# One weight load moved ahead of two others in the opening of an eight-core attention chain

### Which function is being tuned?

```python
# two layers of cross attention (16 heads of 128, 256 keys and one learned key), then an MLP of 1024
for layer in (1, 2):
    h = layer_norm(x)
    qh, kh, vh = h @ wq + bq, ctx @ wk + bk, ctx @ wv + bv      # split into 16 heads of 128
    kh, vh = concat(kh, bias_k), concat(vh, bias_v)
    x = x + softmax(qh @ kh.T / sqrt(128)) @ vh @ wo + bo
x = x + gelu(layer_norm(x) @ w_fc1 + b_fc1) @ w_fc2 + b_fc2
# then grouped attention: 32 query heads of 8, 8 key heads, its own weights and norm
x = layer_norm(x + grouped_attention(x, ctx) @ Wo + bo) * gamma + beta
```

### What does the change do?

Three of SyncE's loads change place; no wait, buffer or other engine's program is changed. The output weights of group 1 are now issued ahead of the key and value weights of job 4 and the query weights of group 3, where they stood behind them. The group mask (`gmask`, 2 KB, read only in the grouped attention at the end) moves from behind the output weights of group 2 to behind the grouped weights `gw`. What `load_wo(1)` waits for: nothing, as its ring place is new.

```diff
             sp.dma_start(wkv[0][:, half:NPKV], wkv_d[3][:, half:NPKV]).then_inc(wkv_in[0], 16)
+            load_wo(1)
             load_wkv(RAW_KV + 1)
             load_wq(RAW_KV)
-            for G in range(1, RAW_QO):
-                load_wo(G)
-
-            sp.dma_start(gmask[:, :], gmask_d).then_inc(gmask_in, 16)
+            load_wo(2)
             for J in range(RAW_KV + 2, 12):
...
             sp.dma_start(gw[:, :], gw_d).then_inc(gw_in, 16)
+            sp.dma_start(gmask[:, :], gmask_d).then_inc(gmask_in, 16)
             load_wkv(12)
```

### What did one profiled run look like?

One profiled execution on the slowest core, in us unless ns is written; L12 is line 12 of the kernel. 1 busy time (PEld: TensorE's weight loads), 2 busy tenths in 40 slices (PEclk: granted clock), 3 DMA queues, 4 the chain that ended last, 5 costly groups with the idle time before them and its releaser, 6 DMA issues.

```text
span 157.6 us, 3631 instructions; the slowest of 8 cores (156.8 to 157.6 us)
## 1 busy us (share of the span) xinstructions
PE 147.9 (94%) x1248; PEld 136.5 (87%) x1248; DVE 104.0 (66%) x327; ACT 104.9 (67%) x289; POOL 79.9 (51%) x85
## 2 busy tenths in 40 slices
PE   6899997999999999999999999999999999699990
PEld 5589996999999989999998999999998998476750
DVE  0377976878758777375669677977733018999953
ACT  3346858695685958516574987687428757999930
POOL 4235652471643738965449375990006999900001
PEclk9999999999999999999999999999999999999999
DMA  5999999998784859980993335099300000000000
GB/s 146 225 304 331 326 324 344 309 332 234 235 255 121 294 149 296 268 254 14 200 335 106 125 92 163 15 195 289 121 4 0 0 0 2 2 4 0 4 0 33
DMA packets 8946, 25.42 MB, mean 161 GB/s; under 512 B 1120, under 2 KB 1376, under 8 KB 8672
## 3 DMA queue, kind: packets, MB, share of 16 engines
q1 hardware_dynamic: 8928, 25.19, 53.5%
HBM read 25.05 MB, written 0.13 MB: 160 GB/s over the span
## 4 chain that ended last, share of the span: by engine, by line
PE 64%; ACT 11%; DMA 11%; DVE 5%; issue 3%; SPq 2%; POOL 2%; POOLq 0%; ACTq 0%; DVEq 0%
PE Ob L1093 8%; DMA wqo_ring<-wo_dram 6%; PE Qb L1056 6%; DMA wkv_ring<-wkv_dram 5%; ACT wqo_ring L711 5%; PE PTb L1079 4%; PE Kb L998 3%; PE Vb L998 3%; PE Kb L999 3%; PE Kb L1000 3%; PE Vb L1000 3%; PE Vb L999 3%; PE Wb L998 2%; PE Sb L998 2%; PE Wb L1000 2%
## 5 line engine op out<-in xcount | busy, mean ns | idle before, releaser
L416 POOL TENSOR_TENSOR wkvl<-wkv_ring,wkvh 128x1024 fp32r<-128x1024 f32 (+1 forms) x15 | 32.3, 2156 | 37.9 <-ACT wkvh L568 34.3
L605 ACT ACTIVATE prob<-Sb,nmax 128x257 f32<-128x257 f32 x32 | 14.9, 472 | 11.4 <-DVE nmax L751 11.1
L547 ACT ACTIVATE keys_hi<-Kb 128x512 fp32r<-128x512 f32 x16 | 9.6, 601 | 14.8 <-PE Kb L1000 12.3
L1093 PE MATMUL Ob<-PT,values 128*128 128x128 f32 x124 | 16.9, 278 | 1.5 <-ACT PT L613 1.4
L998 PE MATMUL Vb<-wkvh,cTl 128*128 128x256 f32 x60 | 17.9, 298 | 0.0
L998 PE MATMUL Kb<-cTh,wkvl 128*128 128x256 f32 x60 | 17.4, 291 | 0.1
L1093 PEld LDWEIGHTS Ob<-PT,values 128*128 128x128 f32 x124 | 15.1, 192 | 2.3 <-ACT PT L613 2.1
L1056 PE MATMUL Qb<-hT,wqo_ring 128*128 128x128 f32 x128 | 16.9, 275 | 0.0
L999 PE MATMUL Kb<-cTl,wkvh 128*128 128x256 f32 x60 | 16.9, 281 | 0.0
L1000 PE MATMUL Kb<-cTh,wkvh 128*128 128x256 f32 x60 | 16.8, 280 | 0.0
L999 PE MATMUL Vb<-wkvl,cTh 128*128 128x256 f32 x60 | 16.8, 280 | 0.0
(11 more groups left out here) (203 smaller groups left out, 441.8 us busy)
## 6 DMA issues: line engine op xcount, KB each, us to landing
wkv_ring<-wkv_dram SPq DMA_DIRECT2D x12, 768.0 KB, 6.8
wqo_ring<-wq_dram SPq DMA_DIRECT2D x16, 256.0 KB, 6.6
wqo_ring<-wo_dram SPq DMA_DIRECT2D x16, 256.0 KB, 6.3
wkv_ring<-w_dram SPq DMA_DIRECT2D x2, 1024.0 KB, 9.2
wkv_ring<-wkv_dram SPq DMA_DIRECT2D x7, 256.0 KB, 7.7
wkv_ring<-wkv_dram SPq DMA_DIRECT2D x2, 512.0 KB, 7.7
rows<-rows_dram SPq DMA_DIRECT2D x1, 704.0 KB, 9.3
gw<-gw_dram SPq DMA_DIRECT2D x1, 640.0 KB, 7.8
```

The lines of the kernel that those rows point to most:

```text
L416: pool.tensor_tensor(wkvl[i][:, part], wkv[J % RAW_KV][:, part], wkvh[i][:, part].bitcast(F32), ALU.subtract).then_inc(wkv_lo, 1)
L605: act.activation(prob[:, h, :], Sb[h][:, 0:T1], ACT.Exp, bias=nmax[:, h:h + 1], accum_out=sums[:, h:h + 1]).then_inc(exp_done, 1)
L1093: ins = pe.matmul(out, values[:, G % RING, t, h * K:(h + 1) * K], PT[G % 2][:, h, t, :], start=(t == 0), stop=(t == TC - 1))
```

### What were the times without the change?

| | |
|---|---|
| profiled execution, its time | 159.41 us |
| its span, slowest core (core 0) | 157.6 us |
| TensorE (PE) busy | 147.9 us, 94% |
| VectorE, ScalarE, GpSimd busy | 104.0, 104.9, 79.9 us |
| granted TensorE clock, eight cores | 0.993 to 1.000 |
| DMA moved, mean over the span | 25.42 MB, 161 GB/s |

### What did the forecast say?

The prediction took the loads to bound the kernel where the change acts, through the output weights of group 1. Minus 1.13 us for the stall plus 0 to 0.3 for new waits, about minus 1.0, gave 158.5 us, range 157.8 to 159.4.

### Did it help?

The kernel now needs 0.57% less time.

The kernel after takes 158.64 us (median of 25 runs; 24 runs of the kernel before gave 159.60 us): ratio 0.9943, 95% interval 0.9928 to 0.9958, or 0.91 us of 159.60. All ratios here leave out the executions that a lower clock on one die made longer. The forecast of 158.5 us, range 157.8 to 159.4, holds it. The span of the slowest core went from 157.6 to 156.8 us, and the page's chain that ended last now gives TensorE 75% and DMA 4%, where it gave 64% and 11%. Lines of the file behind the change count one less than before (L613 is now L612).

What follows compares the result with a forecast made beforehand.

Steps and rivals of the forecast that it cites:

- The weights land near 21 us, before ScalarE is free at about 22.5.: Output weights of group 1: issued at about 12.5 us instead of 15.25, with 1 MB less ahead, some 3 us earlier.
- Job 4 lands later by about 0.8 us.: Key and value weights of job 4: 256 KB later, about 0.8 us, which ScalarE should hardly feel.
- Minus 1.13 us for the stall, plus 0 to 0.3 us of small waits.: TensorE's stall before the sum over the values goes, 1.13 us; new small waits cost 0 to 0.3; about minus 1.0.
- A stall taken out there should reach the end.: Behind the sum over the values at 26.91 us the chain is TensorE's own work, so the saving should reach the end.
- Query weights 3 come last, about 24.3 us, wanted at 24.72; if late, the stall is back in another place.: Query weights of group 3, last of four loads: if they or job 4 land 1.5 us later, about 160.0 us.
- The mask's place is worth nothing that I can see: Moving the group mask's load gains nothing, as the mask is read near the end only.

### Why was the prediction right?

**The main cause, and what shows it.** In the kernel before, the output weights of group 1, issued behind job 4 (key and value weights, 768 KB) and the query weights of group 3, landed at 24.29 us on the slowest core. ScalarE, which runs its program in order, waited 1.78 us for them in front of the copy of the turned probabilities, and TensorE stalled 1.13 us for that copy. Issued ahead of those two they land at 19.9 us on the slowest core after, no core waits for them, and the time falls by 0.91 us (ratio 0.9943, 0.9928 to 0.9958). Three kernels timed on another chip, which granted the full clock in this stretch, bear it out from three sides. With the weights alone moved forward, and the mask left, the ratio was 0.9879 (0.9807 to 0.9951). With every load left in place and only ScalarE's copy of these weights put behind that of the probabilities (and VectorE's subtraction for them one group later), it was 0.9885 (0.9826 to 0.9943). With the weights 256 KB further back, TensorE stalled on all eight cores and the ratio was 1.0088 (1.0028 to 1.0148) (in five of the six executions behind that ratio the clock of single cores fell as well). By the Trainium skill, TensorE: Matmul & The Clock Gate, section Architectural detail: the array is 16× 32×32, not 1× 128×128, ScalarE's queue is strictly first in, first out; the second of these runs agrees, as a change of the order on ScalarE alone, with VectorE following it, was worth as much as moving the load.

**"The weights land near 21 us, before ScalarE is free at about 22.5."** Right. They were issued at 12.40 and landed at 19.9 us on the slowest core, 1 us earlier than estimated; ScalarE took them at 22.95 on the slowest core, without a wait.

**"Job 4 lands later by about 0.8 us."** Mis-sized. It took 7.5 us from an issue at 14.17 on core 0 before, and 9.1 us from 14.07 after, so 21.7 became 23.2 us, 1.5 us later. Core 0 is the worst case: from issue to landing this load took 7.1 us before and 8.2 us after in the mean of the eight cores, 1.1 us more. ScalarE wanted it at 23.20 on core 0, so there is no margin left there, but no wait either. The outcome did not suffer from it.

**"Minus 1.13 us for the stall, plus 0 to 0.3 us of small waits."** The total, about minus 1.0, was near the measured minus 0.91, but the reason for the difference was not a new wait. The 1.13 us was the stall of one core. Two others of the eight stalled 0.46 and 0.58 us, one lost about 0.2 us and four nothing, and the kernel's time is that of its slowest core. From the opening to the queries of group 4 core 0 took 23.90 us before, where a core without a stall takes 22.6, so its span lost 1.3 us, more than the 1.13 us of the stall. After the change another core sets the time, the one whose opening (the first transposes of the normalized input) began latest, at 9.20 us against 8.42 on core 0. Its span is 156.8, and 157.6 minus 156.8 is 0.8 us. What is won is the distance from the worst stalled core to the next limit, not the stall. That the sum came out so near is in part luck: the stall was counted too small and its worth for the whole kernel too large. One execution of each kernel was traced, so this split is an estimate.

**"A stall taken out there should reach the end."** Right. From the queries of group 4 to the end every core takes 125.0 to 125.3 us, before and after.

**"Query weights 3 come last, about 24.3 us, wanted at 24.72; if late, the stall is back in another place."** The place was right, the chance small. In the kernel after they came on core 0 at 14.44 + 9.6 = 24.0 us, TensorE began at 24.54, and no core waited. With the weights alone moved forward, on the other chip, one core of eight got them at 25.7 us, 10.9 us after their issue, and TensorE waited 0.65 us. So the change may have traded a stall that three cores had for one that now and then falls on one.

**"The mask's place is worth nothing that I can see."** Not contradicted: moving the weights alone already gave a gain of that size (ratio 0.9879), and with the mask alone moved ScalarE still waited up to 1.27 us for the output weights. The mask's own worth at full clock was not timed, so anything below some 0.7%, the half width of that interval, stays open.

### What carries over to other kernels?

When an engine works in a fixed order, look for the first operation that waits for a transfer and ask what ready work stands behind it: either bring that transfer forward or put the ready work in front, here they were worth the same within the intervals (ratios 0.9879 and 0.9885). Price a stall by core, not by the slowest core alone: the gain ends where the next core becomes the slowest. And look at the consumers of what is pushed back; here both loads that were overtaken came to within 0.5 us of being late on core 0.

### What was not expected of the hardware?

**The stall, and with it the gain, depends on the clock in a stretch of 14 us.** On two other chips the granted clock was 0.81, between the levels of 1.2 and 2.4 GHz, from 16 to 28 or 30 us, the stretch of the stall. With the loads of the weights in the old order, TensorE then reached the sum of group 1 about 1 us later (27.10 us on one core, against 26.20 and less in the kernel after) and did not stall. Four kernels were timed on the first of these chips, with the weights forward, the weights back, the mask moved or ScalarE's copy put behind. None differed from the kernel before by more than the interval (ratios 0.9966 to 0.9975, each interval reaching over 1). The intervals reach down to 0.992, so it is the missing stall in the trace, not the times, that speaks against a gain there. What the engine did before the fall was continuous work: from 12 to 16 us it was busy for 4.00 of 4.00 us. But it was that in the kernel before too, on the chip where the clock stayed at 1.00; why the chips differ no run shows.

**A long stall can cost more than itself.** With the output weights of group 1 issued 256 KB later, in one execution on the chip of the three kernels above, core 6 got them so late that TensorE stalled 2.84 us, from 26.04 to 28.88. Its waits, and its windows (us, busy us and instructions of TensorE, its weight loads, VectorE, ScalarE, GpSimd, then granted clock, DMA share, GB/s):

```profile
ACT woh L573 <- DMA wqo_ring<-wo_dram: 3.5, 1, 3.5
PE Ob L1092 <- ACT PT L612: 2.8, 1, 2.8
```

```profile
20.00:28.00 8.00, 6.04 (x50) 5.64 (x48) 4.42 (x15) 4.19 (x12) 1.99 (x2) 1.00 1.02 323
28.00:30.00 2.00, 1.12 (x5) 1.12 (x6) 0.91 (x4) 1.89 (x7) 1.58 (x1) 0.57 0.96 289
30.00:32.00 2.00, 2.00 (x11) 2.00 (x11) 1.91 (x9) 1.48 (x5) 1.47 (x2) 0.50 0.99 371
32.00:34.00 2.00, 2.00 (x12) 2.00 (x11) 0.71 (x3) 0.14 (x1) 0.00 (x0) 0.50 1.07 275
34.00:36.00 2.00, 2.00 (x15) 2.00 (x15) 0.84 (x2) 0.27 (x1) 0.00 (x0) 0.73 0.85 254
36.00:38.00 2.00, 2.00 (x20) 2.00 (x19) 1.35 (x3) 2.00 (x4) 0.64 (x1) 1.00 0.98 303
```

After the stall the granted clock is 0.50, the 1.2 GHz level, until between 34 and 36 us, and TensorE does 11 or 12 instructions in 2 us where it does 20 at full clock. From the sum of group 1 to that of group 2 this core took 38.28 - 28.88 = 9.40 us; core 1, with a stall of 1.46 us, kept the full clock and took 33.73 - 27.15 = 6.58, and core 7 kept it too after 1.86 us. The fall cost 2.8 us, as much as the stall. (Cores 4 and 5 of this execution fell to 0.81 at 32 us and stayed there, which looks like another event: their stalls of 1.64 and 1.33 us had been followed by 4 us at full clock.) The Trainium skill, TensorE: Matmul & The Clock Gate, section What's actually happening, has an idle engine drop to half its clock; this trace agrees, with 0.50 behind the idle time. On this chip a single core of the kernel before took 160.1 to 160.3 us at a mean clock of 0.982 to 0.986 in three of eleven executions. Single cores of the kernel with the weights later did so in five of six (160.4 to 161.1 us, 0.982 to 0.989), and no core of the two kernels without the wait did in eight. That may be the same event, and may be why the gain measured there was larger (1.2% against 0.6%, with intervals that overlap), but no such execution of the kernel before was traced, so it stays an inference.
